# Decay differences in a Mamba block: from four TensorE products to a spread transfer and GpSimd

### What does this kernel compute?

```python
dA = jnp.swapaxes(dtc, 2, 3) * A[None, None, :, None]
cs = jnp.cumsum(dA, axis=-1)
seg = cs[..., :, None] - cs[..., None, :]
tri = jnp.tril(jnp.ones((L, L), dtype=bool))
Lmat = jnp.where(tri, jnp.exp(seg), 0.0)
scores = jnp.einsum('bclhn,bcshn->bchls', Cc, Bc) * Lmat
Ydiag = jnp.einsum('bchls,bcshp->bclhp', scores, xdt)
...
rstd = jax.lax.rsqrt(jnp.mean(jnp.square(yg_g), axis=-1, keepdims=True) + EPS)
out = (yg_g * rstd).reshape(Bsz, S, INTER) * norm_w
return out @ out_proj_w.T
```

### What was edited?

The cumulated sums are kept in f32. One transfer per group reads one row of 16 x 128 numbers and writes it to all 128 partitions (8 KB each, 1 MB). Their transpose, `cscol`, is kept for all groups. GpSimd subtracts the column from the row in four operations of 128 x 512, in place, and ScalarE clamps from SBUF in place of PSUM. The four TensorE products per group, their two small loads and their constants go; `csd` has one buffer.

```diff
-            def stack_cs(g):
-                sp.dma_start(csl[CPARTS:CPARTS + GH * CPARTS, :],
-                             d["cs"][bass.ds(g * GH, GH)].rearrange("h c n -> (h c) n")).then_inc(ld_cs, 16)
-                sp.dma_start(csr[0:CPARTS, :].rearrange("c (h n) -> c h n", h=GH),
-                             d["cs"][bass.ds(g * GH, GH)].rearrange("h c n -> c h n")).then_inc(ld_cs, 16)
+            def load_cs(g):
+                sp.dma_start(csd[:], d["cs"][bass.ds(g, 1)].to_broadcast([P, GH * P])).then_inc(ld_cs, 16)
...
                     sp.dma_start(wo_v, d["wout"][bass.ds(g, 1)].rearrange("o p b n -> (o p) b n")
                                  ).then_inc(ld_wo, 16)
                 if not last:
-                    sp.wait_ge(seg_psum, g * 4 + 4)
-                    stack_cs(g + 1)
+                    sp.wait_ge(clamped, g * 4 + 4)
+                    load_cs(g + 1)
...
+            def decay_differences(g):
+                pool.wait_ge(ld_cs, g * 16 + 16)
+                for c in range(4):
+                    pool.tensor_tensor(csd_v[:, c], csd_v[:, c], cscol[:, bass.ds(g * GH + 4 * c, 4)].unsqueeze(2)
+                                       .to_broadcast([P, 4, P]), ALU.subtract).then_inc(differences, 1)
...
-            def group(g, first=False):
+            def group(g, first=False, last=False):
                 if not first:
                     weights_low(g - 1, 1)
                     pool.wait_ge(ywl_ready, g * 2)
                     weights_low(g - 1, 2)
                     weights_low(g - 1, 3)
                 skip_term(g, first)
...
                     group_rstd(g - 1)
+                if not last:
+                    decay_differences(g + 1)
                 weights_low(g, 0)
...
                 for c in cs:
-                    act.wait_ge(seg_psum, g * 4 + c + 1)
-                    act.activation(em[:, c], ps[:, 4 + c % 2, :].rearrange("p (h n) -> p h n", h=4),
-                                   ACT.Relu, scale=-1.0).then_inc(clamped, 1)
+                    act.wait_ge(differences, g * 4 + c + 1)
+                    act.activation(em[:, c], csd_v[:, c], ACT.Relu, scale=-1.0).then_inc(clamped, 1)
...
-            cs_parts()
+            dve.wait_ge(cs_psum, 1)
+            dve.tensor_copy(csrow, ps[:, 7, P:2 * P]).then_inc(cs_step, 1)
             for h in range(2):
                 conv(1, h, par_v[:, 1], banks=2)
+            dve.wait_ge(cst_psum, 1)
+            dve.tensor_copy(cscol[:], ps[:, 4, 0:P]).then_inc(cs_step, 1)
...
-            def segments(g, cs):
-                for c in cs:
-                    if c >= 2:
-                        pe.wait_ge(clamped, g * 4 + c - 1)
-                    pe.matmul(ps[:, 4 + c % 2, :], csl[:], csr[:, 512 * c:512 * c + 512],
-                              start=True, stop=True).then_inc(seg_psum, 1)
...
                 else:
-                    pe.wait_ge(u_done, g * 2)
-                    pe.wait_ge(ld_cs, g * 32 + 32)
-                    segments(g, (0, 1))
-                    out_proj(g - 1, first=second, between=g)
+                    out_proj(g - 1, first=second)
...
                 pe.wait_ge(xdt_ready, g * 2 + 2)
+                if not first:
+                    pe.wait_ge(u_done, g * 2)
```

More of the change, by code:

```diff
@@ L65 @@
 DT_MIN, DT_MAX = 0.001, 100.0
-CPARTS = 3
 NE = 8
@@ L104, in build @@
         dA = sb("dA", [P, P])
-        csl = sb("csl", [P, P], BF16)
-        csr = sb("csr", [P, GH * P], BF16)
+        csd = sb("csd", [P, GH * P])
+        csd_v = csd[:, :].rearrange("p (c h n) -> p c h n", c=4, h=4)
+        cscol = sb("cscol", [P, P])
         sqs = sb("sqs", [P, P])
@@ L212, in build @@
         z, nz, ez, ez1, lnz, dz, rz = (em_s[:, n * P:(n + 1) * P] for n in range(7))
-        csres = em_s[:, 7 * P:8 * P]
-        csparts = em_s[:, 8 * P:8 * P + CPARTS * P // 2].bitcast(BF16).rearrange("p (c n) -> p c n", c=CPARTS)
+        csrow = em_s[:, 7 * P:8 * P]
         re_ = B[:, GB * PADW:GB * PADW + 4 * DM].rearrange("p (b n) -> p b n", b=4)
@@ L226, in build @@
         be_high, be_ready, wol_last = sem("be_high"), sem("be_ready"), sem("wol_last")
-        cs_stored, ld_cs, ld_csconst = sem("cs_stored"), sem("ld_cs"), sem("ld_csconst")
+        cs_stored, ld_cs, cst_psum = sem("cs_stored"), sem("ld_cs"), sem("cst_psum")
         ld_kq = [sem(f"ld_kq{s}") for s in range(SLOTS)]
@@ L243, in build @@
             sem, ["proj_psum", "tap_done", "conv_step", "silu_done", "cpar_set"])
-        cb_psum, cb_ready, cs_psum, cs_step, seg_psum, clamped, decay_done, em_ready = map(
-            sem, ["cb_psum", "cb_ready", "cs_psum", "cs_step", "seg_psum", "clamped", "decay_done", "em_ready"])
+        cb_psum, cb_ready, cs_psum, cs_step, differences, clamped, decay_done, em_ready = map(
+            sem, ["cb_psum", "cb_ready", "cs_psum", "cs_step", "differences", "clamped", "decay_done", "em_ready"])
         xtok_psum, xdt_ready, xd_ready, gate_psum, sg_done, y_psum, u_done, yg_ready = map(
@@ L320, in _ @@
             sp.dma_start(wgate[:], d["wgate"]).then_inc(ld_wdt, 16)
-            sp.dma_start(csl[:], d["csl"]).then_inc(ld_csconst, 16)
-            sp.dma_start(csr[:], d["csr"]).then_inc(ld_csconst, 16)
             sp.dma_start(wg[:], d["wbc"][0]).then_inc(ld_wg, 16)
@@ L338, in _ @@
             sp.dma_start(wg[:], d["wg"][0]).then_inc(ld_wg, 16)
-            def stack_cs(g):
-                sp.dma_start(csl[CPARTS:CPARTS + GH * CPARTS, :],
-                             d["cs"][bass.ds(g * GH, GH)].rearrange("h c n -> (h c) n")).then_inc(ld_cs, 16)
-                sp.dma_start(csr[0:CPARTS, :].rearrange("c (h n) -> c h n", h=GH),
-                             d["cs"][bass.ds(g * GH, GH)].rearrange("h c n -> c h n")).then_inc(ld_cs, 16)
-            sp.wait_ge(cs_step, 4)
-            sp.dma_start(d["cs"], csparts).then_inc(cs_stored, 16)
+            def load_cs(g):
+                sp.dma_start(csd[:], d["cs"][bass.ds(g, 1)].to_broadcast([P, GH * P])).then_inc(ld_cs, 16)
+            sp.wait_ge(cs_step, 1)
+            sp.dma_start(d["cs"].rearrange("g (h n) -> (g h) n", h=GH), csrow).then_inc(cs_stored, 16)
             sp.wait_ge(cs_stored, 16)
-            sp.wait_ge(ld_csconst, 32)
-            stack_cs(0)
+            load_cs(0)
             sp.wait_ge(proj_psum, 4)
@@ L448, in group @@
                     group_rstd(g - 1)
+                if not last:
+                    decay_differences(g + 1)
                 weights_low(g, 0)
+            pool.wait_ge(cs_step, 2)
+            decay_differences(0)
             group(0, first=True)
@@ L454, in _ @@
                 group(g)
-            group(NG - 1)
+            group(NG - 1, last=True)
             weights_low(NG - 1, 1)
@@ L931, in _ @@
         def _(pe):
+            steady = cst[:, 0:256].bitcast(BF16)
             def keep_warm(n, bank):
                 for _ in range(n):
-                    pe.matmul(ps[:, bank, :], identb[:], csr[:, 0:512], start=True, stop=True)
+                    pe.matmul(ps[:, bank, :], identb[:], steady, start=True, stop=True)
             def transpose_xn(n, src, bank):
@@ L1140, in _ @@
             project_attention(1)
-            pe.wait_ge(ld_csconst, 32)
             keep_warm(14, 5)
@@ L1168, in _, with out_proj @@
             project(wc_v, 2, proj_psum)
-            def out_proj(g, first=False, between=None, last_group=False):
+            pe.wait_ge(cs_step, 1)
+            pe.transpose(ps[:, 4, 0:P], csrow, ident).then_inc(cst_psum, 1)
+            def out_proj(g, first=False, last_group=False):
                 if not first:
@@ L1174, in out_proj @@
                 for n in range(3):
-                    if n == 2 and between is not None:
-                        segments(between, (2, 3))
                     for b in range(GB):
@@ L1218, in group @@
                 if first:
-                    pe.wait_ge(ld_cs, 32)
-                    segments(g, (0, 1))
                     pe.wait_ge(silu_done, 4)
@@ L1226, in group @@
                             last.then_inc(cb_psum, 1)
-                    segments(g, (2, 3))
                     gates(g, first=True, halves=(0,))
                 else:
-                    pe.wait_ge(u_done, g * 2)
-                    pe.wait_ge(ld_cs, g * 32 + 32)
-                    segments(g, (0, 1))
-                    out_proj(g - 1, first=second, between=g)
+                    out_proj(g - 1, first=second)
                 for h in range(2):
@@ L1305 @@
     import numpy as np
-    from ml_dtypes import bfloat16 as bf16
     import concourse.bacc as bacc
@@ L1329 @@
     a["cst"] = cst
-    csl = np.zeros((P, P), bf16)
-    csl[:CPARTS] = 1
-    csr = np.zeros((P, GH, P), bf16)
-    for h in range(GH):
-        csr[CPARTS * (h + 1):CPARTS * (h + 2), h] = -1
-    a["csl"], a["csr"] = csl, csr.reshape(P, GH * P)
     a["x"] = np.asarray(x).reshape(P, DM)
@@ L1376 @@
         d[name] = nc.dram_tensor(f"in_{name}", v.shape, mybir.dt.from_np(v.dtype), kind="ExternalInput").ap()
```

(2 more changed lines are left out.)

### What does the profiler show before the change?

How to read it: one execution, slowest core, us unless ns; L and a number is a source line. 1 busy time by engine, 2 the same in 40 slices (tenths; PEclk the granted TensorE clock), 3 DMA queues, 4 the chain that set the end, 5 groups by cost and what they waited for, 6 DMA issues and landing times.

```text
span 407.6 us, 7876 instructions
## 1 busy us (share of the span) xinstructions
PE 389.6 (96%) x2694; PEld 276.7 (68%) x2705; DVE 284.8 (70%) x585; ACT 279.7 (69%) x490; POOL 105.5 (26%) x76
## 2 busy tenths in 40 slices
PE   7999998999999979999999999999999999997996
PEld 2668422222232227998999898999989899964775
DVE  1658686888876125996875769587575948977992
ACT  1231586778778713678977888797887879989422
POOL 1600100000000000003734645373564537351000
PEclk9999999999999999999999999999999999999999
DMA  8813499884330000686596776769677674550000
GB/s 289 336 31 60 91 362 302 276 283 97 122 122 2 0 2 0 217 322 240 206 367 219 257 292 246 264 219 359 224 252 295 244 264 185 191 220 0 2 0 26
DMA packets 12156, 76.30 MB, mean 187 GB/s; under 512 B 3832, under 2 KB 5240, under 8 KB 7144
## 3 DMA queue, kind: packets, MB, share of 16 engines
q1 hardware_dynamic: 12136, 76.04, 52.7%
HBM read 71.74 MB, written 0.36 MB: 177 GB/s over the span
## 4 chain that ended last, share of the span: by engine, by line
PE 78%; ACT 7%; DVE 5%; DMA 5%; issue 2%; SPq 2%; ACTq 0%; POOL 0%
PE ps L1158 28%; PE ps L1186 9%; PE ps L1028 6%; PE ps L1286 6%; PE ps L994 5%; PE ps L1017 4%; PE ps L982 4%; PE ps L1251 3%; PE ps L949 3%; DMA arena_a<-in_ctx 2%; DMA wo<-in_wout 2%; SPq L288 2%; DVE small L685 2%; PE ps L1200 2%; ACT arena_a L500 1%
## 5 line engine op out<-in xcount | busy, mean ns | idle before, releaser
L685 DVE TENSOR_REDUCE small<-ps 128x1 f32<-128x1024 f32 x64 | 76.6, 1222 | 19.0 <-PE ps L994 17.2
L430 POOL TENSOR_TENSOR wo_low<-wo,wo_high 128x1024 fp32r<-128x1024 f32 x30 | 70.9, 2385 | 36.9 <-ACT wo_high L545 21.4
L500 ACT ACTIVATE arena_a<-ps 128x512 f32<-128x512 f32 x128 | 68.6, 601 | 17.2 <-PE ps L1017 16.3
L1158 PE MATMUL ps<-xT,wg 128*128 128x128 f32 x576 | 67.1, 275 | 0.0
L1158 PEld LDWEIGHTS ps<-xT,wg 128*128 128x128 f32 x576 | 65.7, 192 | 0.0
L1158 PE MATMUL ps<-xT,wx 128*128 128x128 f32 x512 | 59.2, 276 | 0.0
L1158 PEld LDWEIGHTS ps<-xT,wx 128*128 128x128 f32 x512 | 57.8, 192 | 1.2 <-issue 1.2
L761 DVE SCALAR_TENSOR_TENSOR arena_b<-ps,cpar,arena_b 128x127 f32<-128x127 f32 (+2 forms) x168 | 44.3, 339 | 2.9 <-ACT arena_b L521 2.6
L1017 PE MATMUL ps<-arena_b 98*128 98x512 bf16 x128 | 41.1, 382 | 2.6 <-ACT arena_b L482 0.7
L545 ACT ACTIVATE wo_high<-wo 128x1024 fp32r<-128x1024 f32 x32 | 31.9, 1044 | 14.3 <-DMA wo<-in_wout 14.3
L1017 PEld LDWEIGHTS ps<-arena_b 98*128 98x128 bf16 x128 | 11.9, 96 | 43.8 <-ACT arena_a L500 30.0
(11 more groups left out here) (156 smaller groups left out, 595.3 us busy)
## 6 DMA issues: line engine op xcount, KB each, us to landing
wx<-in_wx SPq DMA_DIRECT2D x8, 2048.0 KB, 7.7
wg<-in_wg SPq DMA_DIRECT2D x8, 2048.0 KB, 7.7
wo<-in_wout SPq DMA_DIRECT2D x8, 2048.0 KB, 7.7
we<-in_we SPq DMA_DIRECT2D x8, 1024.0 KB, 10.4
arena_a<-in_ctx SPq DMA_DIRECT2D x3, 1024.0 KB, 11.9
arena_b<-arena_b SPq DMA_DIRECT2D x42, 64.0 KB, 2.4
wg<-in_wbc SPq DMA_DIRECT2D x1, 2048.0 KB, 12.9
wo<-in_wbc SPq DMA_DIRECT2D x1, 2048.0 KB, 9.5
```

Source lines behind the costliest of these rows:

```text
L430: pool.tensor_tensor(wo_l[:, 2 * q:2 * q + 2], wo_v[:, 2 * q:2 * q + 2], wo_h[:, 2 * q:2 * q + 2], ALU.subtract).then_inc(wol_ready, 1)
L500: act.activation(pb[:, b % 8], ps[:, score_bank(s, b), :], ACT.Exp, scale=SCALE).then_inc(probs, 1)
L685: dve.tensor_reduce(mx[:, c:c + 1], ps[:, 2 * (c % 2):2 * (c % 2) + 2, :], AX.XY, ALU.max).then_inc(row_maxed, 1)
L1158: last = pe.matmul(ps[:, banks + b // HB, P * (b % HB):P * (b % HB) + P], w[:, b, k], xT[:, k], start=k == 0, stop=k == KC - 1)
```

### How long did it take before?

| | us |
|---|---|
| median of 3 runs (lowest, highest) | 410.48 (409.35, 411.05) |
| profiled execution, its time | 409.43 |
| its span in the profile | 407.6 |
| PE busy in the span | 389.6 (96%) |
| VectorE busy | 284.8 (70%) |
| ScalarE busy | 279.7 (69%) |
| GpSimd busy | 105.5 (26%) |
| share of TensorE in the chain that ended last | 78% |

### Did it help?

Run time went up by 5.1%.

The changed kernel takes 431.0 us (429.07 to 433.29, 4 runs) against 410.42 us, a ratio of 1.0507 (95% interval 1.0450 to 1.0563): 5% slower. Its profiled execution has a span of 429.4 us for 407.6.

A forecast was written before the change was run, and what follows sets the result against it. The prediction took a ring of waits, 24.7 us a group against TensorE's 23.81 before, as the bound: six turns add 5.4 us, groups 0 and 1 give back about 1.2, net about +4 on 410.5. Predicted 414.6 us, range 405 to 422.

The forecast's parts named there:

- TensorE would need 22.9 us a group without the four products: TensorE's group of 23.81 us loses two pairs of products with constants at 0.45 us each, 0.9 us, leaving about 22.9.
- The differences take 4.0 us a group: Four GpSimd half-width operations with a broadcast operand, each about 1.0 us, half of 1.91, so 4.0 us in all.
- The rows land 2.7 us behind the weights: The extra 1 MB transfer, queued behind the output weights, adds about 2.7 us, priced by the 64 KB to 2 MB slope.
- The shared row read by all partitions: Slow case: if all partitions' read of one row is slow, the ring grows each time, up to 422 us.
- The ring is 24.7 us: Output product end to next: weights 7.7, rows 2.7, differences 4.0, subtractions 4.75 + 4.70, products 0.5, hand-overs 0.3 us.
- the six groups: Between the output products of groups 0 and 6 the ring runs six times at 0.9 us more each, +5.4 us.
- Ahead of the ring, in groups 0 and 1, 1.2 us come back: The TensorE products saved in groups 0 and 1, ahead of the ring, give back about 1.2 us.
- Behind the ring nothing changes: After the ring's six turns, the kernel's end has no such products, so nothing is saved there.

### Why was the prediction wrong: the right ring, without VectorE in it?

The main cause of the 20.6 us by which the kernel got slower (431.0 for 410.4) is the place of GpSimd's differences: they stand between the arrival of the output weights and the weight subtractions that the next output product needs, and wait there for the spread rows of cumulated sums, which come behind those weights. That closes a ring, a loop of waits from the end of one output product to the end of the next, and it pushes the subtractions on to VectorE's low parts of the group's result, which stretches both: a group takes 26.8 us where TensorE's work had set 23.8. With a second buffer for the rows and the differences moved into a stretch in which GpSimd had nothing to do, the same work and the same traffic took 404.1 us, 1.2% less than the kernel before; with GpSimd's order alone changed, so that two subtractions come ahead of the differences, 415.1 us.

Point by point, what was forecast (414.6 us, at most 422) and what came:

- **TensorE would need 22.9 us a group without the four products.** It does: 22.92 us in the run with a second buffer and the differences moved.
- **The differences take 4.0 us a group.** 4.03 us. **The rows land 2.7 us behind the weights.** 2.6 us. The shared row read by all partitions was not slow.
- **The ring is 24.7 us, from weights, rows, differences, four subtractions and two products.** This is the step that failed. Each term held, but one was missing: between the second and the third subtraction GpSimd waits for VectorE's low parts. In one group of the changed kernel these began at 304.82 us; at their length of before, 2.3 us, they would have been done at 307.1, ahead of the second subtraction's end at 310.6, and the wait would have cost nothing. But the differences push two subtractions on to them, and there they took 7.28 us, so that GpSimd stood for 1.62 us. Over the six groups these waits are 9.9 of the 12.4 us by which the ring was missed. The rest was not taken apart; the first turn is the longest, 27.6 us, and the other five take 26.5 to 26.7.
- **Ahead of the ring, in groups 0 and 1, 1.2 us come back.** Instead 3.0 us were lost. The rows of group 1 took 10.92 us from issue to landing, and the differences, and then the subtractions, waited for them; GpSimd then stood another 1.28 us for the low parts. The forecast had left out the transfers that were still under way or queued ahead of them: weights for three stages, 7 MB in all with the rows of two groups, asked for between 173 and 184 us.
- **Behind the ring nothing changes.** 1.1 us were lost. TensorE, which had waited between its last output products, started the gate projection at a lower granted clock (0.79 in the mean of 371.9 to 376.5 us), and the half of it that takes 3.57 us at full clock took 4.58.

By terms: six groups at 2.1 us more than forecast are 12.4 us, the start 4.2, the end 1.1, together 17.7; the span grew by 21.8 where about 4 had been forecast.

Taking the conflict with VectorE away while the ring stays wins nothing: with one wait more on GpSimd, which keeps the weight subtractions back until the low parts are done, these fell to 3.02 us, and the kernel took 435.6 us. What the conflict costs by itself no run shows; its part above is read from GpSimd's waits. The bytes of the extra 1 MB a group are excluded as a cause: they were whole in the run at 404.1 us.

The chain of waits for the start and for the end in the changed kernel (start us, us, what; line 1153 is the gate projection there):

```profile
183.68 10.92 DMA csd<-cs_rows
...
209.59 0.86 PE ps L1181 x2
...
370.10 0.94 PE ps L1181 x2
...
371.89 4.58 PE ps L1153 x32
```

### What carries over to other kernels?

Before work is moved to an engine with idle time, write down what stands behind it in that engine's order, and follow each of those until the sum comes back to where it began: an engine busy for a third of the time can still set the pace through its order. Work that can be done early should get its input a turn early (a second buffer) and stand where its engine waits for something else; here the same 4 us of GpSimd a group cost 20.6 us in one place and, with a second buffer, nothing in another. And ask which operations of other engines the moved ones will now run beside: a wait that seems to be there for data may be what keeps two engines apart.

### What did the runs show of the hardware?

**VectorE and GpSimd took turns, one operation at a time.** Two of the stretched low parts in the changed kernel, from timelines of VectorE, and GpSimd's operation of the same kernel from the page's part 5 (the two numbers behind the first bar are busy us and mean ns of one):

```profile
305.93 2.44 DVE L809 SCALAR_TENSOR_TENSOR yw_low<-arena_b,cpar,yw_high 128x128 fp32r<-128x128 f32 x1
...
308.30 2.48 DVE L809 SCALAR_TENSOR_TENSOR yw_low<-arena_b,cpar,yw_high 128x128 fp32r<-128x128 f32 x1
```

```profile
L429 POOL TENSOR_TENSOR wo_low<-wo,wo_high 128x1024 fp32r<-128x1024 f32 x30 | 71.3, 2399 | 11.2 <-DVE yw_low L809 11.2
```

An operation of 0.34 us lasts as long as the GpSimd operation beside it, 2.4 us, and the profile counts it as busy for all of that: VectorE's busy share rose with no work added. The convolution on VectorE, which has one input in PSUM, ran at its usual 0.26 us each beside the same subtractions: 6.22 us for 24, and 3.16 us for 12 in the same kernel where GpSimd stood.

```profile
163.42 3.16 DVE L763 SCALAR_TENSOR_TENSOR arena_b<-ps,par,arena_b 128x127 f32<-128x127 f32 x12 [1.14 <-ACT arena_b L524]
...
312.02 6.22 DVE L763 SCALAR_TENSOR_TENSOR arena_b<-ps,cpar,arena_b 128x127 f32<-128x127 f32 x24
```

So in these traces it is the operations with two inputs in SBUF that are held up. It goes both ways: in the run with a second buffer for the rows and GpSimd's order as in the changed kernel, four products of `em` on VectorE (two SBUF inputs, 2.5 us alone) met the four differences (4.03 us alone) in group 0, and both were longer. Its timelines of VectorE and of GpSimd:

```profile
188.23 5.08 DVE L870 TENSOR_TENSOR arena_b<-arena_b 128x512 f32<-128x512 f32 x4 [1.63 <-ACT arena_b L579]
```

```profile
188.38 5.83 POOL L429 TENSOR_TENSOR arena_b<-arena_b,cscol 128x512 f32<-128x512 f32 x4
```

The Trainium skill, page "SBUF — State Buffer", section "Who interferes with whom", states this as a rule: a VectorE instruction with two SBUF inputs contends with a GpSimd instruction that reads SBUF, and the one that comes second waits until the first is done, while a VectorE instruction with at most one SBUF input (outside the two-port modes) doesn't contend. The traces here agree, with 2.44 and 2.48 us beside a GpSimd operation of 2.40 us, and with 0.26 us for the convolution.

**TensorE's clock fell after some of its waits.** In the changed kernel the granted clock was 0.50, the 1.2 GHz level, in the 0.9 us after the last output products of group 0, and 0.77 in the 4.7 us behind that; before it TensorE had stood 1.6 us between its output products until GpSimd was done. It had stood as long in groups 3 to 5, and there the clock behind was 1.00 (291.4 to 296.5 us, for one); what makes the difference the runs don't show. In the run with the differences in GpSimd's idle stretch, where these waits are gone, the granted clock is 1.00 from 200 to 345 us.
